# Resampling windows read from a position-major grid in memory instead of turned on TensorE in every step

### What does this kernel compute?

```python
# layer 0: agent attention on the group-normed x, then two projections
x = x + _L0_conv_ref(_gn(x), ...)
# layer 1: up by 2 with 12 taps, bias, leaky ReLU, clamp, down by 2 with 12 taps
x = x + _L1_conv_ref(_gn(x), bias, up_filter, down_filter)

def _L1_conv_ref(x, bias, up_filter, down_filter):
    y = _upfirdn2d_sep(x, up_filter, UP, 1, PADDING, float(UP * UP))
    y = y + bias[None, :, None, None]
    y = jnp.where(y >= 0, y, y * SLOPE) * GAIN
    y = jnp.clip(y, -CLAMP, CLAMP)
    return _upfirdn2d_sep(y, down_filter, 1, DOWN, (0, 0, 0, 0), 1.0)
```

### What does the change do?

The normed input is written unpadded (`x2n`) and turned once: 16 transposes for a pair of tiles, in four blocks of eight image rows. ScalarE copies each block from PSUM to `turned`, and SyncE stores it into `grid_dram`, a scratch in memory of two pairs x 48 x 48 positions, each with its 256 channels as 1 KB. The borders of the grid are zeroed once, in the opening, by eight stores of SyncE. In a step, one load for each of the two windows brings 117 (or 110) positions x 1 KB into one of seven slots of `raw`; SyncE issues the first window's, and in two of three steps GpSimd the second's. `win_copy` and `win_rest` read `raw` in SBUF where they read PSUM. The `cut` of every step, the padded copies and their borders are gone. With the PSUM banks that this frees, some parts of image 1 that run between the steps get other banks and other steps; the sums over rows of image 1's pooling go from VectorE to GpSimd. The operators are laid out column-major to match, and some setup semaphores are merged.

```diff
-                def cut(s):
-
-                    if s >= 2:
-                        pe.wait_ge(win_low, STEPS * b + s - 1)
-                    for j in range(2):
...
-                            ins = pe.transpose(psum[0:WIN_N, 4 + s % 2, at:at + P],
-                                               xpad_run[:, 2 * pair + c, start:start + WIN_N], ident[:])
-                    ins.then_inc(win_made, 1)
+                def turn_x2(pair, q):
...
+                    for k in range(2):
+                        for c in range(2):
+                            at = BLOCK_ROWS * W * q + P * k
+                            ins = pe.transpose(psum[:, 4 + q % 2, CELL * k + P * c:CELL * k + P * c + P], x2n[:, c, at:at + P], ident[:])
+                    ins.then_inc(turn_made, 1)
...
                     for k in range(CT):
-                        if (i, k) == (NT - 1, 2):
...
-                            cut(0)
-                            cut(1)
+                        if (i, k) == (4, 2):
+                            pe.wait_ge(x2_ready, NT * b + 4)
+                            group_stats(2 * b, 7, range(2), stat1_ready, gstat1_ready)
+                        if (i, k) in TURN0_AT:
+                            for q in TURN0_AT[i, k]:
+                                turn_x2(0, q)
...
-                    if s + 2 < STEPS:
-                        cut(s + 2)
+                    if TURN1_AT <= s < TURN1_AT + BLOCKS:
+                        turn_x2(1, s - TURN1_AT)
                     if s + 1 < STEPS:
                         up(s + 1)
```

```diff
+        def ring_free(eng, b, s):
+
+            g = STEPS * b + s
+            if g >= RAW:
+                eng.wait_ge(win_low, g - RAW + 1)
+
+        def load_window(eng, b, s, j, loaded):
...
+            for q in range(blocks_of(patch) + 1):
+                eng.wait_ge(block_stored[q], 32 * (2 * b + pair + 1))
...
+            eng.dma_start(raw[0:rows * cols_, g % RAW, CELL * j:CELL * j + CELL],
+                          bass.AP(tensor=grid_dram.tensor, offset=cell(pair, k0, l0), ap=steps + [[1, CELL]]))\
+                .then_inc(loaded[g % RAW], 16)
...
+            def clear_borders():
+
+                for pair in range(2):
+                    for row, rows in ((-GRID_TOP, GRID_TOP), (H, GRID - GRID_TOP - H)):
+                        sp.dma_start(bass.AP(tensor=grid_dram.tensor, offset=cell(pair, row, -GRID_LEFT),
...
+            clear_borders()
             sp.wait_ge(w_split, 2)
             load_xT(0, 1)
...
+                for q in range(BLOCKS):
+                    store_block(b, 0, q)
+                for s in range(RAW):
+                    load_windows(b, s)
...
+                for s in range(RAW, STEPS):
+                    load_windows(b, s)
+                    if s in STORE1_AT:
+                        store_block(b, 1, STORE1_AT.index(s))
...
+                for step in range(STEPS + LEAD):
+                    if step < STEPS and on_pool(step):
+                        ring_free(pool, b, step)
+                        load_window(pool, b, step, 1, raw_load_pool)
+                    s = step - LEAD
...
+                def win_copy(s):
+
+                    g = STEPS * b + s
+                    act.wait_ge(raw_load[g % RAW], 16 * raw_loads(g, False))
+                    if on_pool(s):
+                        act.wait_ge(raw_load_pool[g % RAW], 16 * raw_loads(g, True))
+                    if s >= 2:
+                        act.wait_ge(up_made, g - 1)
+                    copy(win_hi[0:WIN_N, s % 2, :], raw[0:WIN_N, g % RAW, :]).then_inc(win_high, 1)
```

More of the change, by code:

```diff
@@ L69 @@
 STRIP_TAPS = 4 * (MR + MC)
[L70 to L75, removed]
+GRID, GRID_TOP, GRID_LEFT = 48, 7, 9
+CELL = 2 * P
+BLOCK_ROWS = 8
+BLOCKS = H // BLOCK_ROWS
 BANK_ROWS = HALF // W
@@ L120, with on_pool, raw_loads @@
 RING = 4
-LAST_BN_AT, STAT1_AT, NORM1_AT, PAD1_AT = 1, 2, 3, 9
+RAW = 7
+LAST_BN_AT, STAT1_AT, NORM1_AT, X2N_AT, TURN1_AT = 1, 2, 3, 9, 10
+TURN0_AT = {(5, 3): (0, 1), (6, 1): (2, 3)}
+STORE1_AT = (19, 20, 22, 23)
+LEAD = 8
+def on_pool(s):
+    return s % 3 != 2
+def raw_loads(g, pool):
+    steps = [k % STEPS for k in range(g % RAW, g + 1, RAW)]
+    return sum(on_pool(s) if pool else 2 - on_pool(s) for s in steps)
+PW_LOAD_AT, XT_LOAD_AT, OUT_AT, MIX_OUT_AT = RAW + 2, (26, 31), (27, 36), 32
 RSQRT_PARTS = 12
 NORM_PARTS, NORM_GAPS = RSQRT_PARTS + 4, 3
[L126 to L129, removed]
+ROWS_AT, BN_AT = (4, 5, 6, 7, 14, 17, 18), (9, 10, 13, 14)
+STAT_AT, NORM_AT, XN_AT = 15, 16, (26, 28, 30, 32)
+COLS_AT = {17: (0, 1), 18: (2, 3), 19: (4, 5), 20: (6,)}
+POOLED_AT, MIX_AT, CONV_AT, PW_AT, TURN_AT = 22, 24, 28, 36, 43
+NEXT_ROWS_AT = {3: (0,), 4: (1,), 6: (2,), 7: (3,), 9: (4,), 10: (5,), 12: (6,)}
 TAP_STEPS = 5
+ZEROS, MATRICES, STRIPS, PICKS = range(1, 5)
+PAR_TURNED, TAPS_SPREAD, B1_MADE, DOWN_TURNED = range(1, 5)
 TAPS_AROUND = (0, 1, 2, 3, 5, 6, 7, 8)
@@ L365, in build @@
         tap_made = sem("tap_made")
-        strip_setup, strip_split, strip_stored, strip_load = [sem(n) for n in ("strip_setup", "strip_split", "strip_stored", "strip_load")]
+        strip_split, strip_load = sem("strip_split"), sem("strip_load")
         z_made, z_ready = sem("z_made"), sem("z_ready")
@@ L415, in xT_low_part, with x2n_part @@
             return eng.tensor_tensor(xT_ring(n, 1), xT[:, n, :], xT_ring(n, 0).bitcast(F32), ALU.subtract)
[L417 to L427, removed]
+        def x2n_part(t, half):
+            of = x2[:, t, HALF * half:HALF * half + HALF].rearrange("p (b h w) -> p b w h", h=BLOCK_ROWS, w=W)
+            return x2n[:, t % 2, HALF * half:HALF * half + HALF].rearrange("p (b w h) -> p b w h", h=BLOCK_ROWS, w=W), of
         def seen(d):
@@ L444, in agent_back, with load_x @@
             eng.dma_start(at_in[AG * hh:AG * hh + AG, :, HD * hh:HD * hh + HD], src).then_inc(at_loaded, 16)
+        def ring_free(eng, b, s):
[4 more added lines that the diff above has]
+            g = STEPS * b + s
+            pair, patch = UNITS[2 * s + j]
+            for q in range(blocks_of(patch) + 1):
+                eng.wait_ge(block_stored[q], 32 * (2 * b + pair + 1))
+            if s < RAW and b == 0:
+                eng.wait_ge(border_zeroed, 16 * 8)
+            k0, l0, rows, cols_ = window(*patch)
+            down, right = [CELL, rows], [GRID * CELL, cols_]
+            steps = [down, right] if patch[0] == RIGHT else [right, down]
+            eng.dma_start(raw[0:rows * cols_, g % RAW, CELL * j:CELL * j + CELL],
+                          bass.AP(tensor=grid_dram.tensor, offset=cell(pair, k0, l0), ap=steps + [[1, CELL]]))\
+                .then_inc(loaded[g % RAW], 16)
         @block.sync
         def _(sp):
-            def load_x(i):
-                for t in range(CT):
+            def load_x(i, ts=range(CT)):
+                for t in ts:
                     if i:
@@ L474, in agent_bounce, with border, store_block, load_windows @@
                     agent_back(sp, i, hh)
+            def clear_borders():
+                for pair in range(2):
+                    for row, rows in ((-GRID_TOP, GRID_TOP), (H, GRID - GRID_TOP - H)):
+                        sp.dma_start(bass.AP(tensor=grid_dram.tensor, offset=cell(pair, row, -GRID_LEFT),
+                                             ap=[[GRID * CELL, GRID], [CELL, rows], [1, CELL]]),
+                                     border(GRID, rows)).then_inc(border_zeroed, 16)
+                    for col, n in ((-GRID_LEFT, GRID_LEFT), (W, GRID - GRID_LEFT - W)):
+                        sp.dma_start(bass.AP(tensor=grid_dram.tensor, offset=cell(pair, 0, col),
+                                             ap=[[CELL, H], [GRID * CELL, n], [1, CELL]]),
+                                     border(H, n)).then_inc(border_zeroed, 16)
+            def border(rows, n):
+                zero = agg[0:rows].rearrange("p t a -> p (t a)")[:, 0:CELL]
+                return zero.rearrange("p (o c) -> p o c", o=1).broadcast_to([rows, n, CELL])
+            def store_block(b, pair, q):
+                sp.wait_ge(turn_ready, 2 * BLOCKS * b + BLOCKS * pair + q + 1)
+                for k in range(2):
+                    sp.dma_start(bass.AP(tensor=grid_dram.tensor, offset=cell(pair, BLOCK_ROWS * q, W // 2 * k),
+                                         ap=[[GRID * CELL, W // 2], [CELL, BLOCK_ROWS], [1, CELL]]),
+                                 turned[:, q, CELL * k:CELL * k + CELL]).then_inc(block_stored[q], 16)
+            def load_windows(b, s):
+                ring_free(sp, b, s)
+                load_window(sp, b, s, 0, raw_load)
+                if not on_pool(s):
+                    load_window(sp, b, s, 1, raw_load)
             def store(b, pair, half):
@@ L555, in image @@
                 if ahead:
-                    load_x(b + 1)
-                    load_pw()
-                store(b, 0, 0)
-                if ahead:
-                    mix_bounce(b + 1)
-                store(b, 0, 1)
```

(116 more changed lines are left out.)

157 lines of the change are left out of this document (70 added, 87 removed).

### What does the profiler show before the change?

How to read it: one execution, slowest core, us unless ns; L and a number is a source line. 1 busy time by engine, 2 the same in 40 slices (tenths; PEclk the granted TensorE clock), 3 DMA queues, 4 the chain that set the end, 5 groups by cost and what they waited for, 6 DMA issues and landing times.

```text
span 548.6 us, 7809 instructions; the slowest of 8 cores (540.7 to 548.6 us)
## 1 busy us (share of the span) xinstructions
PE 502.3 (92%) x2963; PEld 438.8 (80%) x2963; DVE 331.4 (60%) x738; ACT 229.2 (42%) x398; POOL 150.5 (27%) x254
## 2 busy tenths in 40 slices
PE   0399979888999999999999999888999999999996
PEld 0255979877588888898999999877588888999996
DVE  5662567894531278987654658894631367665564
ACT  0421523473330025675655533473430035765563
POOL 8310164665251001202060044664260001200000
PEclk9989989999999999999998999999999999999998
DMA  8640821000101113000321100000100000010102
GB/s 207 200 162 16 231 103 74 1 0 23 41 18 32 50 39 116 2 24 16 108 100 54 39 1 0 2 1 23 43 17 5 1 1 1 1 39 0 40 1 78
DMA packets 16790, 26.18 MB, mean 48 GB/s; under 512 B 5229, under 2 KB 6013, under 8 KB 16753
## 3 DMA queue, kind: packets, MB, share of 16 engines
q1 hardware_dynamic: 11553, 17.20, 10.2%
q10 hardware_dynamic: 5200, 8.48, 4.9%
HBM read 19.10 MB, written 4.90 MB: 44 GB/s over the span
## 4 chain that ended last, share of the span: by engine, by line
PE 70%; DVE 15%; DMA 5%; POOL 5%; ACT 2%; issue 2%; SPq 0%; ACTq 0%; DVEq 0%; POOLq 0%
PE psum L1573 63%; PE psum L1863 6%; DMA reg_a<-in_w2T 3%; DVE reg_f_r L415 1%; DVE reg_y L1129 1%; POOL reg_y L678 1%; DVE reg_a_r L1373 1%; DVE reg_a L1312 1%; DVE reg_f_r L1453 1%; DVE reg_m_r L1373 1%; DMA reg_m<-agent_scratch 1%; ACT reg_a L809 1%; POOL reg_m L662 1%; POOL reg_m L661 1%; DVE reg_y L1296 1%
## 5 line engine op out<-in xcount | busy, mean ns | idle before, releaser
L1453 DVE TENSOR_TENSOR reg_f_r<-psum,reg_f_r 117x512 fp32r<-117x512 f32 x90 | 61.9, 689 | 64.0 <-ACT reg_f_r L809 63.8
L809 ACT ACTIVATE reg_f_r<-psum 117x512 fp32r<-117x512 f32 x90 | 53.7, 598 | 58.8 <-PE psum L1863 58.1
L1573 PEld LDWEIGHTS psum<-op_dn,reg_y 128*128 128x128 f32 x512 | 67.6, 193 | 6.2 <-DVE reg_y L1487 0.7
L1573 PE MATMUL psum<-reg_a_r,reg_f_r 128*128 128x392 f32 x264 | 65.5, 348 | 4.2 <-DVE reg_a_r L1373 2.8
L1573 PE MATMUL psum<-op_dn,reg_y 128*128 128x117 f32 (+5 forms) x512 | 67.2, 274 | 0.0
L1573 PE MATMUL psum<-reg_f_r,op_up 119*128 119x512 f32 x192 | 60.7, 424 | 0.8 <-DVE reg_f_r L1453 0.8
L1007 ACT ACTIVATE reg_y<-psum 128x512 f32<-128x512 f32 x90 | 53.8, 597 | 17.4 <-PE psum L1573 10.3
L1863 PE MATMUL psum<-ident,reg_a 128*117 128x128 f32 x360 | 56.3, 280 | 0.2
L1573 PEld LDWEIGHTS psum<-reg_a_r,reg_f_r 128*128 128x128 f32 x264 | 48.8, 192 | 5.6 <-issue 4.4
L1863 PEld LDWEIGHTS psum<-ident,reg_a 128*117 128x117 f32 x360 | 45.9, 183 | 1.6 <-DVE x L1468 1.0
L991 ACT ACTIVATE reg_a<-x,small 128x416 f32<-128x416 f32 (+2 forms) x24 | 15.1, 669 | 69.0 <-DVE small L1122 69.0
(11 more groups left out here) (207 smaller groups left out, 994.7 us busy)
## 6 DMA issues: line engine op xcount, KB each, us to landing
xin<-in_x SPq DMA_DIRECT2D x8, 512.0 KB, 3.6
reg_a<-in_x_turned SPq DMA_DIRECT2D x4, 1024.0 KB, 7.7
out<-x SPq DMA_DIRECT2D x16, 256.0 KB
reg_a<-in_proj ACTq DMA_DIRECT2D x1, 1024.0 KB, 9.1
reg_a<-in_w1T ACTq DMA_DIRECT2D x1, 1024.0 KB, 12.2
reg_y<-in_pwT ACTq DMA_DIRECT2D x1, 1024.0 KB, 10.3
w_k<-in_wk ACTq DMA_DIRECT2D x1, 1024.0 KB, 5.4
w_q<-in_wq ACTq DMA_DIRECT2D x1, 1024.0 KB, 7.9
```

Of the source, the lines that this page charges most:

```text
L809: return act.activation(out_, in_, ACT.Copy, scale=scale)
L1453: dve.tensor_tensor(win_lo[0:WIN_N, s % 2, :], psum[0:WIN_N, 4 + s % 2, :], win_hi[0:WIN_N, s % 2, :].bitcast(F32), ALU.subtract).then_inc ...
L1573: return pe.matmul(out_, lhsT, rhs, start=start, stop=stop, **kw)
```

### How fast was the old version?

| | |
|---|---|
| time, median of 3 | 549.85 us (549.67 to 550.47) |
| the profiled execution | 550.89 us |
| its span on the slowest core | 548.6 us (8 cores: 540.7 to 548.6) |
| TensorE busy | 502.3 us, 92% |
| weight loads of TensorE | 438.8 us, 80% |
| VectorE, ScalarE, GpSimd busy | 331.4, 229.2, 150.5 us |
| granted TensorE clock, dies 0 and 1 | 0.997, 0.992 |
| DMA | 16790 packets, 26.18 MB |
| the turns of the windows (L1863) | 360 records |

### Faster or slower?

The kernel now needs 0.68% more time.

The changed kernel takes 1.0068 of the time of the kernel before (95% interval 1.0043 to 1.0092), about 3.7 us more. Its runs took 552.1 to 556.5 us, but for two of 592.0 and 589.6 us in which the cores of one die had a granted clock of 0.80 to 0.85; runs of that slow kind are left out of every ratio here.

What follows compares the result with a forecast made beforehand. The prediction took TensorE to bound the 45 steps of each image. From 549.85 us it took 45 for the turns and added 4 for new turns, 3 for first windows and 5 for borders: about 517 us, 8 times in 10 between 503 and 538.

Steps and rivals of the forecast that it cites:

- TensorE bounds the steps, and the turns hold 0.50 of 2.02 us: In both images' 45 steps TensorE is the bound; removing the four turns from every step saves 90 x 0.50 = 45 us.
- The change gives back 32 turns, 4 us: On TensorE, 32 turns at 0.125 us each are added back, 4 us in all.
- The new step should be about 1.52 us, still set by `up` and `down`: In the resampling steps of both images, a step falls from 2.02 to about 1.52 us, still bound by TensorE's products.
- The windows' packets cost 1.13 us a step and stay hidden: In each step, 234 packets of 77 ns on 16 engines take 1.13 us, under the new step's time.
- packets of twice 77 ns: In the steps, slow 1 KB packets make windows the bound at 2.25 us, kernel 583 us; chance of slower 0.13.
- 3 us for the first windows of both images: Before each image's steps, first windows go through memory (store, then load) behind the last two output tiles; 3 us allowed.
- 5 us for the cleared borders ahead of w2T: In the opening, 2560 border packets take 12 us of the engines while w2T's load is on the path; 5 us allowed.

### Why was the prediction wrong?

The prediction was 517 us, 33 us faster; the kernel came out 3.7 us slower. The main cause of the measured outcome is the 45 steps of image 0, in which the work that prepares image 1 runs between the steps. From the first to the last of them, in the median of the eight cores, they went from 96.0 to 106.3 us, while the same 45 steps in image 1, where no other image's work runs between, went from 88.4 to 73.3. The forecast had taken 20.5 us off each image (45 times 0.50, less half of the 4 us for the new turns), so image 0 accounts for about 31 of the 37 us by which it was off. Had image 0 gained the same 15.1 us, the kernel would be about 25 us faster than it is. Two edits together gave back 17.4 of those 25: with most of GpSimd's work for image 1 left out and the two 1 MB loads of image 1 moved back behind the agents' round trip through memory, image 0's steps took 88.9 us and the kernel 0.978 of the time before.

- *TensorE bounds the steps, and the turns hold 0.50 of 2.02 us.* The bound is right for image 1: its step became 1.58 to 1.59 us, with no hole in the weight loads. The gain there is 0.43 us and not 0.50, since 0.50 is the length of the turns' weight loads, which reach past the start of the next ones; by the starts in the rows of the kernel before, `up` began 0.44 us after the turns (506.67 less 506.23).
- *The change gives back 32 turns, 4 us.* Half of what it should be: 16 turns for each of two pairs in each of two images are 64, as the trace has them, 8 us at the same price.
- *"The new step should be about 1.52 us, still set by `up` and `down`", times 90.* This step failed. It was read from a late step of image 1 and used for both images, and two moves of the change had no term in the sum: that of the row sums from VectorE to GpSimd, and that of image 1's two 1 MB loads from behind the agents' way through memory to ahead of it. In image 0 the shorter steps met three things: GpSimd's sums of image 1's rows, and window loads between them, stood ahead of its norm of a tile that TensorE now has to turn in the middle of the stage (TensorE idle for 5.6 us on the slowest core, for 1.1 us with most of these additions left out); the agents of image 1 were stored to memory beside a 1 MB load and the windows (8.7 us; 2.7 with the loads moved back, 2.3 in the median of the kernel before); and GpSimd's small convolution of them ran with window loads between, which stretched it least (16.0 us from the agents' landing to their product, 14.9 before). TensorE's order has the agents' product between two steps, so it waited, and the granted clock then fell to half: 32 products took 7.0 us for 3.7, and the steps behind them 3.0 us for 1.6. The two numbers that move the 1 MB loads were alone worth 12 us in this stage, and the kernel then took 542.3 us (one timed run) beside 549.7 for the kernel before.
- *The windows' packets cost 1.13 us a step and stay hidden.* Right for image 1: the packets of SyncE's queue took 61 ns, less than the 77 assumed, and the way in which the forecast saw the kernel get slower, packets of twice 77 ns, is not the way it took. What was missing is that in image 0 the engines were also asked for image 1's input in those microseconds. With the 1 MB loads at nearly the same time from ScalarE's queue, the agents' store still took 8.5 us. The Trainium skill, in "DMA: Bandwidth & Descriptors", section "Issuing engines are not separate DMA queues", says that transfers started by different engines run on the same 16 DMA engines and interleave; this run agrees.
- *3 us for the first windows of both images.* Too little. Ahead of image 1 alone the stretch from the last step of image 0 to its first step grew by 3.7 us, and by 3.6 us with the two loads moved; the first windows' way through memory, a store and then a load of 4 us, lies at its end.
- *5 us for the cleared borders ahead of w2T.* Near in size: w2T was used at 76.0 us instead of 70.0 in the median of the cores, 6 us later, and the first step of image 0 came 7 us later. That the borders are the reason was not shown; no run left them out.

What stays open: with both edits image 0's steps still take 15.6 us more than image 1's; 7.6 of these the kernel before had too (96.0 beside 88.4). The traces show candidates that no run took apart: the loads of image 1's last two input tiles, beside which the DMA engines of the changed kernel were 0.96 busy from 220 to 230 us; a half clock that remained around the turn of the second pair; and ScalarE's four norms of image 1's input, 1.23 us each, directly ahead of a window's copy. What the half clock cost is known in one place only, as an estimate: of the 12.5 us from one step to the next around the agents' product on the slowest core, 5.2 remain with the loads moved and 3.2 are the wait, which leaves 4.2 us for the clock. It was at half for 31 us of image 0's steps (median of the cores), and for 12 with the loads moved; what the rest of that time cost stays open.

### What carries over to other kernels?

A step's gain read where the step runs alone holds only there; where other work is woven into the same steps, list for every engine and queue what else it does in one order, and ask who waits for its last item. When a change redraws the schedule, give every piece of work that moves a term of its own, the bulk loads above all: here a small round trip through memory, which the old schedule had ahead of two 1 MB loads and the new one behind them, cost TensorE a wait and time at half its clock, and two changed numbers turned a loss of 4 us into a gain of 7. Replacing compute by loads also spends issue time: 0.6 to 0.9 us for each load of 117 rows, which one queue alone could not carry.

### What did the runs show of the hardware that was not expected?

The issue of one window load (117 rows of 1 KB) took 0.78 us in the median on SyncE and 0.59 us on GpSimd. The same page of the Trainium skill, "DMA: Bandwidth & Descriptors", section "Issuing engine by pattern", calls the path of SyncE and ScalarE generally faster; as to the time in the issuing engine, this trace shows the opposite.

VectorE's passes were longer while GpSimd added rows. VectorE's timeline of the changed kernel; GpSimd's additions there ended at 250.4 us:

```profile
248.87 0.68 DVE L1598 TENSOR_SCALAR reg_y<-reg_y 128x512 f32<-128x512 f32 x1
...
251.37 0.42 DVE L1598 TENSOR_SCALAR reg_y<-reg_y 128x512 f32<-128x512 f32 x1
```

The same clamp on the same shape took 0.68 and 0.42 us. On the eight cores the 61 clamps of image 0 that ran beside such an addition took 0.68 us in the median, the 275 others 0.42; with most of the additions left out, only 8 ran beside one, and the median of the other 328 was still 0.42. So the clamp is longer beside GpSimd's additions; what the two engines share was not tested.

From 270 to 299 us TensorE was busy 22.39 of 29 us at a granted clock of 1.00 (its level of 2.4 GHz); the last 2.4 us of these belong to the wait of 3.2 us that ended at 299.84. The next 19 us had a mean of 0.55, most of it at the lower level, 1.2 GHz. In the kernel with the two loads moved, where that wait is gone, the clock stayed at 1.00 in this stretch. One long wait is not needed for it: with all window loads from SyncE the clock was at half for 20 to 27 us of image 1's steps on each of the eight cores, though in the 20 us ahead of each fall no wait of TensorE was longer than 2.2 us.
